# Routing tokens to experts during the graph stage: ranks and scatters in batches, expert tiles of 128 rows

### What is the reference?

```python
# N = 4096 tokens, D = 256, F = 1024, E = 8 experts, top K = 2; adj is 4096 x 4096 float32
mask = adj > 0
head = mask / max(sqrt(sum(mask * mask, -1)), 1e-12)
inc  = adj + head
x    = x + (inc @ layernorm(x)) / sum(inc, -1)            # the graph stage

flat = layernorm(x)
gates = softmax(flat @ router_w + router_b)
top_vals, top_idx = top_k(gates, 2);  top_vals /= sum(top_vals)
comb = one-hot of top_idx weighted by top_vals            # N x E
hidden = relu(flat @ w1[e] + b1[e])                       # F wide
x = x + sum_e comb[:, e] * (hidden @ w2[e] + b2[e])       # the expert stage
```

### What does the change do?

The two experts of a token are now found in the graph stage. Every batch of four token tiles gets its top two, its ranks (by products with a triangular matrix and with ones, added to a running base of each expert) and its places by small VectorE and TensorE steps that stand between those of the token tiles. The rows (two float16 halves, the first expert's one-hot, the gap of the logits and the token's number, 1088 bytes in all) are read back from a DRAM table into `pay`, and GpSimd scatters each of them twice by indirect DMA to `expert_rows`, in which every expert has a region of its own. The last four token tiles go in two pairs, from `pay_last`, with no trip through the first table. The inversion by one-hots, its tables and the gathers are gone.

The expert stage works on tiles of 128 rows, 64 without a condition and up to 7 more: SyncE reads a tile's row number and issues one DMA transpose straight from `expert_rows` into one of 16 slots of `x_t`, with a small load of the gate's data. ReLU's first half is done on ScalarE and the second on VectorE. GpSimd issues one indirect DMA a tile, once the one before has landed. The product of tile s stands before the second product of tile s - 1.

```diff
--- before.py
+++ after.py
...
-        TT = 2 * P
-        EXPERT_TILES = 2 * N // TT + E - 1
-        HALVES = 2 * EXPERT_TILES
-        LATE = 3
-        FULL_TILES = 2 * N // TT
-        EARLY = 4
-        SLOTS = 2 * NT
+        EXPERT_TILES = 2 * N // P + E - 1
+        FULL_TILES = 2 * N // P
+        XS = 16
+        BT = 4
+        REGION = N + P
+        TABLE_END = E * REGION
+        LATE = NT - BT
+        STEPS = 14
...
-        xtab = nc.dram_tensor("expert_inputs", [N, XROW // 2], U32, kind="Internal").ap()
-
-        logits = sb("logits", [P, NT, E], F32)
+        xtab = nc.dram_tensor("token_inputs", [N, D], U32, kind="Internal").ap()
+        xs = nc.dram_tensor("expert_rows", [TABLE_END + P, ROW], U32, kind="Internal").ap()
...
+        x_t = sb("x_t", [P, XS, 2 * DC, P], F16)
...
+        def parts(t, u, h):
+
+            if is_static(t) and t >= LATE:
+                return pay_last[:, t - LATE, :].bitcast(F16)[:, h * D:(h + 1) * D]
+            return xhl[:, u % 2, h, :]
+
         def experts_looped(eng, step):
 
 
             always = lambda s: ExitStack()
-            for s in range(3):
-                step(s, s % 2, always)
-            with eng.Fori(0, (FULL_TILES - 4) // 2) as i:
-                step(i * 2 + 3, 1, always)
-                step(i * 2 + 4, 0, always)
+            for s in range(XS):
+                step(s, s, always)
+            with eng.Fori(2, FULL_TILES // 8) as i:
+                for u in range(8):
+                    step(i * 8 + u, 8 + u, always)
             used = eng.value_load(tiles_used[0:1, 0:1], min_val=FULL_TILES, max_val=EXPERT_TILES)
             asked = lambda s: eng.If(used > s) if s >= FULL_TILES else ExitStack()
-            for s in range(FULL_TILES - 1, EXPERT_TILES):
-                step(s, s % 2, asked)
+            for s in range(FULL_TILES, EXPERT_TILES):
+                step(s, 8 + s % 8, asked)
             return asked
...
+            def take(s, r):
+                if not is_static(s) or s >= XS:
+                    sp.wait_ge(product1, (s - 7) * 2)
+                    sp.sem_inc(sp_waited, 1)
+                    sp.wait_ge(scattered, (s - 7) * 16)
+                    sp.sem_inc(sp_waited, 1)
+                row = sp.value_load(tile_row[0:1, bass.ds(s, 1)], min_val=0, max_val=TABLE_END)
+                sp.dma_start_transpose(x_t[:, r, :, :], xs[bass.ds(row, P), 0:D].bitcast(F16)).then_inc(x_landed[r], 16)
+                sp.dma_start(meta[:, r, :], xs[bass.ds(row, P), D:D + 10]).then_inc(x_landed[r], 16)
 
             sp.wait_ge(multiplied, GROUPS * NT)
             sp.wait_ge(w_stored, 16 * 2 * (E - 2))
...
+            load(0)
+            load(1)
...
+            sp.wait_ge(bases_ready, 1)
+            for e in range(E):
+                end = sp.value_load(base_i[0:1, e:e + 1], min_val=0, max_val=TABLE_END)
+                sp.dma_start(xs[bass.ds(end, P), :], pad_row[:]).then_inc(pads_written, 16)
+            sp.wait_ge(routed, 1)
+            sp.wait_ge(pads_written, 16 * (E + 1))
+            sp.wait_ge(row_scattered, 16 * 2 * NT)
+            for s in range(4):
+                take(s, s)
+            arrived(0)
+            arrived(1)
+            sp.wait_ge(xnT_psum, NT)
+            for b in range(2):
+                sp.wait_ge(x2_stored[b], 16 * (NT // 2))
+            sp.dma_start(b2_all.rearrange("p e d -> p (e d)"),
+                         b2.rearrange("(o e) d -> o (e d)", o=1).broadcast_to([P, E * D])).then_inc(b2_loaded, 16)
+            load(2)
+            for s in range(4, 8):
+                take(s, s)
+            load(3)
+            arrived(2)
+            for s in range(8, 12):
+                take(s, s)
+            load(4)
+            sp.wait_ge(w_parted, 4 * E)
+            sp.dma_start(w_hl[E - 1, 1].rearrange("p h w -> p (h w)"), w_parts[:].rearrange("p h w -> p (h w)")
+                         ).then_inc(w_stored, 16)
+            arrived(3)
+            for s in range(12, XS):
+                take(s, s)
+            load(5)
+            arrived(4)
+            load(6)
...
+            with sp.Fori(2, FULL_TILES // 8) as i:
+                for u in range(8):
+                    take(i * 8 + u, 8 + u)
...
-        def dve_routing(dve):
-            V = nc.vector
-            top_two(dve, NT - LATE, NT)
+            one = slice(0, 1)
             dve.wait_ge(multiplied, GROUPS * NT)
-            V.tensor_tensor(either[:].rearrange("p e t -> p t e"), chosen[:, 0, :, :], chosen[:, 1, :, :], ALU.add).then_inc(chosen_ready, 1)
-            V.tensor_tensor(gap[:], best[:, 1, :], best[:, 0, :], ALU.subtract).then_inc(gap_ready, 1)
...
-                V.tensor_tensor(half_hot[:, q % 2, :, :], spread(lanes_b[:, 0:HALVES].rearrange("p (o h) -> p o h", o=1), [P, QS, HALVES]),
-                                spread(slot_hi_i[:, js].rearrange("p (j o) -> p j o", o=1), [P, QS, HALVES]), ALU.is_equal
-                                ).then_inc(half_ready, 1)
-                dve.wait_ge(half_ready, q + 1)
-                V.tensor_tensor(half_val[:, q % 2, :, 0, :], half_hot[:, q % 2, :, :],
-                                spread(tok_hi[:, q * QS:(q + 1) * QS].rearrange("p (j o) -> p j o", o=1), [P, QS, HALVES]),
-                                ALU.mult).then_inc(half_hi_ready, 1)
-                V.tensor_tensor(lane_hot[:, q % 2, :, :], spread(lanes_b[:].rearrange("p (o h) -> p o h", o=1), [P, QS, P]),
-                                spread(slot_lo_i[:, js].rearrange("p (j o) -> p j o", o=1), [P, QS, P]), ALU.is_equal
-                                ).then_inc(hot_ready, 1)
...
+            dve.wait_ge(rank_read, 2 * (NT // 4 + 1))
+            V.tensor_copy(base_i[:], base[:]).then_inc(bases_ready, 1)
+            V.tensor_tensor(n_tok[one], base[one], region[one], ALU.subtract).then_inc(table, 1)
+            dve.wait_ge(table, 1)
+            V.tensor_scalar(n_pad[one], n_tok[one], float(P - 1), None, ALU.add).then_inc(table, 1)
+            dve.wait_ge(table, 2)
+            V.tensor_scalar(n_tiles_i[one], n_pad[one], 7, None, ALU.arith_shift_right).then_inc(table, 1)
+            dve.wait_ge(table, 3)
+            V.tensor_tensor_scan(tile_end[one], ones_row[one, 0:E], n_tiles_i[one], 0.0, ALU.mult, ALU.add).then_inc(table, 1)
...
                 pe.wait_ge(w_resident, e + 1)
-                pe.wait_ge(x_t_ready[u], both_halves(s, u))
+                pe.wait_ge(x_landed[r], landed(s, r))
+                wait(pe, relu_act, (s - 1) * 4)
                 for f in range(FC):
-                    if f % 2 == 0:
-                        wait(pe, relu_ready, (s - 1) * FC + f + 2)
-                    o = h_ps[:, f, :]
+                    if f == FC // 2:
+                        wait(pe, relu_dve, (s - 1) * 4)
+                    o = h_ps[:, u, f, :]
                     n = 0
                     for wh, xh in ((0, 0), (0, 1), (1, 0)):
                         for c in range(DC):
                             m = nc.tensor.matmul(o, w_res[:, bass.ds(e, 1), 0, wh, c * F + f * P:c * F + (f + 1) * P
                                                           ].rearrange("p o f -> p (o f)"),
-                                                 x_t[:, u, xh * DC + c, :], start=(n == 0), stop=(n == 3 * DC - 1))
+                                                 x_t[:, r, xh * DC + c, :], start=(n == 0), stop=(n == 3 * DC - 1))
                             n += 1
-                    if f % 2 == 1:
+                    if f % (FC // 2) == FC // 2 - 1:
                         m.then_inc(product1, 1)
...
+            def hidden(s, r):
+                u = r % 2
                 e = tile_e(act, s)
-                for f in range(part * FC // 2, (part + 1) * FC // 2):
-                    if f % 2 == 0:
-                        act.wait_ge(product1, s * (FC // 2) + f // 2 + 1)
-                    if f % (FC // 2) == 0:
-                        wait(act, h_lo_ready, (s - 1) * 2 + f // (FC // 2) + 1)
-                    nc.scalar.activation(h_f[:, f, :], h_ps[:, f, :], ACT.Relu, bias=b1s[:, bass.ds(e, 1), f],
-                                         scale=ch[:, bass.ds(e, 1)]).then_inc(relu_ready, 1)
-                    if f % (FC // 2) == FC // 2 - 1:
-                        act.wait_ge(relu_ready, s * FC + f + 1)
-                        if f < FC // 2:
-                            wait(act, product2, s - 1)
-                        fs = slice(f + 1 - FC // 2, f + 1)
-                        nc.scalar.activation(h_hl[:, u, 0, fs, :], h_f[:, fs, :], ACT.Copy).then_inc(h_hi_ready, 1)
...
+            def hidden(s, r):
+                u = r % 2
+                e = tile_e(dve, s)
+                dve.wait_ge(product1, s * 2 + 2)
+                wait(dve, h_hi_ready, s - 1)
+                if is_static(s) and s == 0:
+                    dve.wait_ge(scaled, 3)
+                for f in range(FC // 2, FC):
```

(229 more changed lines are left out.)

599 lines of the change are left out of this document (232 added, 367 removed).

### Where does the old version spend its time?

One profiled execution on the slowest core, in us unless ns is written; L12 is line 12 of the kernel. 1 busy time (PEld: TensorE's weight loads), 2 busy tenths in 40 slices (PEclk: granted clock), 3 DMA queues, 4 the chain that ended last, 5 costly groups with the idle time before them and its releaser, 6 DMA issues.

```text
span 1000.0 us, 22576 instructions
## 1 busy us (share of the span) xinstructions
PE 900.8 (90%) x6917; PEld 805.3 (81%) x6918; DVE 609.8 (61%) x1172; ACT 629.9 (63%) x1057; POOL 394.8 (39%) x340
## 2 busy tenths in 40 slices
PE   0689999999999999999997237999999999999994
PEld 0579998989989899998996125888888888888883
DVE  5768787887878878878778941334334333343331
ACT  5778778787777877778765104655565555555660
POOL 3402133221233212333124120666666666666643
PEclk9889999999999999999998558999999999999997
DMA  7754766566765567565434747554454544545432
GB/s 233 286 212 160 274 234 235 195 208 263 244 222 205 199 262 257 216 209 197 176 111 188 275 124 277 119 83 75 71 80 71 80 73 75 79 74 79 78 59 34
DMA packets 95688, 164.87 MB, mean 165 GB/s; under 512 B 48864, under 2 KB 82976, under 8 KB 87328
## 3 DMA queue, kind: packets, MB, share of 16 engines
q1 hardware_dynamic: 32944, 127.28, 35.2%
q0 software_dynamic: 13824, 19.18, 13.0%
q10 hardware_dynamic: 48880, 17.88, 7.4%
HBM read 119.88 MB, written 35.00 MB: 155 GB/s over the span
## 4 chain that ended last, share of the span: by engine, by line
PE 85%; DVE 7%; issue 3%; DMA 2%; ACT 2%; POOL 0%; POOLq 0%; DVEq 0%; ACTq 0%; SPq 0%
PE acc_ps L1241 22%; PE h_ps L497 19%; PE y_ps L512 18%; PE acc_ps L1246 12%; PE tr_ps L1226 11%; PE lg_ps L1270 1%; DMA w_resident<-split_weights 1%; ACT mask L844 1%; DVE lane_hot L413 1%; DVE adj_tiles L1046 1%; PE ep_ps L1261 1%; DVE stats L1014 1%; DMA x_gathered<-expert_inputs,g_idx 1%; DVE half_val L410 1%; DVE half_hot L406 1%
## 5 line engine op out<-in xcount | busy, mean ns | idle before, releaser
L1241 PE MATMUL acc_ps<-cur,inc_hi 128*128 128x512 f32 x1024 | 372.8, 401 | 2.6 <-DVE inc_lo L1061 2.6
L1246 PE MATMUL acc_ps<-cur,inc_lo 128*128 128x256 f32 x1024 | 292.5, 291 | 5.5 <-DVE inc_lo L1061 5.5
L551 ACT ACTIVATE h_f<-h_ps,b_scaled,relu_scale 128x256 f32<-128x256 f32 x288 | 142.9, 561 | 176.1 <-issue 94.9
L1241 PEld LDWEIGHTS acc_ps<-cur,inc_hi 128*128 128x128 f32 x1024 | 195.2, 191 | 41.3 <-DVE inc_lo L1061 3.0
L605 DVE TENSOR_TENSOR h_hl<-h_f,h_hl 128x1024 f16<-128x1024 f32 x72 | 88.2, 1226 | 225.0 <-ACT h_hl L558 225.0
L497 PE MATMUL h_ps<-x_t,w_resident 128*128 128x256 f16 x1728 | 199.4, 277 | 18.1 <-DMA x_t<-x_gathered 11.1
L1061 DVE TENSOR_TENSOR inc_lo<-tr_ps,inc_hi 128x1024 fp32r<-128x1024 f32 x128 | 156.1, 1219 | 96.2 <-ACT inc_hi L856 96.2
L497 PEld LDWEIGHTS h_ps<-x_t,w_resident 128*128 x1728 | 171.5, 99 | 40.3 <-issue 18.6
L1246 PEld LDWEIGHTS acc_ps<-cur,inc_lo 128*128 128x128 f32 x1024 | 196.2, 192 | 7.3 <-DVE inc_lo L1061 6.0
L512 PE MATMUL y_ps<-w_resident,h_hl 128*128 x1728 | 194.4, 273 | 0.0
L512 PEld LDWEIGHTS y_ps<-w_resident,h_hl 128*128 128x128 f16 x1728 | 168.9, 98 | 19.7
(11 more groups left out here) (133 smaller groups left out, 604.9 us busy)
## 6 DMA issues: line engine op xcount, KB each, us to landing
adj_tiles<-in_adj_dram SPq DMA_DIRECT2D x32, 2048.0 KB, 8.4
w_in<-in_L_ffn_w_dram SPq DMA_DIRECT2D x16, 1024.0 KB, 10.9
split_weights<-w_parts SPq DMA_DIRECT2D x16, 1024.0 KB, 8.7
w_resident<-split_weights SPq DMA_DIRECT2D x8, 2048.0 KB, 9.4
x_in<-in_x_dram SPq DMA_DIRECT2D x8, 512.0 KB, 5.4
x_res<-in_x_dram SPq DMA_DIRECT2D x32, 128.0 KB, 8.0
out_dram<-x ACTq DMA_DIRECT2D x32, 128.0 KB, 1.7
expert_inputs<-xhl ACTq DMA_DIRECT2D x32, 128.0 KB, 1.8
```

Of the source, the lines that this page charges most:

```text
L551: nc.scalar.activation(h_f[:, f, :], h_ps[:, f, :], ACT.Relu, bias=b1s[:, bass.ds(e, 1), f], scale=ch[:, bass.ds(e, 1)]).then_inc(relu_rea ...
L1241: return nc.tensor.matmul(acc, inc_hi[:, g % 2, j * P:(j + 1) * P], cur[:, jc, :, :].rearrange("p h d -> p (h d)"), start=(jc == 0), stop= ...
L1246: return nc.tensor.matmul(acc[:, 0:D], inc_lo[:, g % 2, j * P:(j + 1) * P], cur[:, jc, 0, :], start=False, stop=False)
```

### What were the times without the change?

| what | value |
|---|---|
| median time of 3 runs | 1002.08 us (999.84 to 1003.43) |
| the profiled execution: time, span | 1001.84 us, 1000.0 us |
| busy in the span: PE, DVE, ACT, POOL | 900.8, 609.8, 629.9, 394.8 us |
| share of the chain that ended last: PE, DVE | 85%, 7% |
| inc_lo on DVE from 100 to 500 us: instructions | 103 |
| inc_lo, one for each quarter of a token tile, mean | 1219 ns |
| h_hl on DVE, 128 x 1024, mean | 1226 ns |
| DMA share, 100 to 500 us; 680 to 800 us | 0.63; 0.49 |
| granted TensorE clock: 100 to 500 us; 550 to 590 us; 620 to 950 us | 1.00; 0.50; 1.00 |

### What was predicted before the run?

The prediction took TensorE as the limit in the graph and expert stages, waiting for the routing between them. Its terms summed as 1002 - 38 - 21 - 2 + 10 + 5 = 956 us, range 930 to 990.

### Faster or slower?

The edit cost 15.2% of the run time.

The changed kernel takes 1153.16 us (median of 4 runs, 1152.09 to 1156.54) against 1002.04 us: 1.152 times as long, 95% interval 1.1505 to 1.1538. It is slower by 151 us; 956 us was forecast.

A forecast was written before the change was run, and what follows sets the result against it.

The forecast's parts named there:

- 68 tiles at 5.24 us, 356 us: Expert stage: about 68 tiles of 128 rows at 5.24 us take 356 us instead of 377, 21 us less.
- The strongest other side: Expert stage: weight loads hold the first product; 6.03 us a tile, 54 us more, kernel about 1025 us; slower given 0.08.
- The work between the stages: Between graph and expert stage: routing, one-hots and gather go, so full-rate expert work starts 38 us earlier, at 570 us.
- The number of tiles: Expert stage: tiles of 128 rows halve some 1,000 padded rows, giving about 68 tiles.
- the tail: End of the kernel: one scatter instead of two, 2 us less.
- The graph stage: Graph stage: added small VectorE steps come in lumps larger than 0.75 us, giving 10 us of TensorE stalls.
- The scatter chain in the expert stage: Expert stage: each scatter waits for the last one's landing, 4.2 us plus 0.9 overhead, barely inside 5.24; 5 us more.

### Why was the prediction wrong?

**The main cause, outright.** 130 of the 151 us are there because TensorE's queue works out the weights' address of the first product from the expert's number (FUSED_REGOPS in the rows, two for three matmuls), at 124 ns for each address, and four addresses for six matmuls last 496 ns. With tiles of 256 rows this hid behind 654 ns of columns. With tiles of 128 rows the columns last 6 x 56 = 336 ns and the addresses set the pace, 87 ns a matmul, in twice as many matmuls per row. With the address made constant in this one product and all else left, the changed kernel took 1023.2 us instead of 1153.2; the same edit in the kernel before changed nothing (ratio 0.9994, interval 0.9980 to 1.0007). With half of the addresses constant it took 1041.7 us, which fits a price for each address that is hidden behind columns and not one in proportion. With 5 of 6 matmuls cut to 64 columns the first product still took 4.0 to 4.3 us behind every second product at full pace.

**The step that failed** is the term "68 tiles at 5.24 us, 356 us". It took the time of 48 matmuls of 256 columns and halved it with the columns. What measured: a first product of 4.18 us where 2.62 was assumed, a second of 2.79, and 0.9 us of gaps; the expert products took 549 us. Most of the gaps belong to the same cause. In the longer one, before the second product, the queue reads the expert's number (a load of 0.32 us and the steps around it); with the constant address in the first product alone the 0.7 us there was gone, and only 0.2 us before the first product stayed.

**The strongest other side** (128-column matmuls held by their weight loads, 71 ns as a floor, 1025 us) had the right product and the right direction, but not the cause and not the size. The 71 ns of the 78-column products was measured at the half clock (1.2 GHz), and it is no floor at the full one: the run with constant addresses had 56 ns for 128 columns, loads included. By these 56 ns, 78 columns at half the clock come to about 68 ns, an estimate, so most of the 71 were columns. The Trainium skill, "TensorE: Matmul & The Clock Gate", section "Back-to-back issue gap", gives about 81 ns for a sustained stream of load and matmul pairs at 128 columns, and about 56 ns for a matmul in isolation. By that rule the 87 ns would have looked like the array's own pace, 3.9 us a product. No trace here agrees with 81 ns as a limit of the array: without computed addresses a whole product of 48 pairs took 2.68 us, 56 ns a pair.

**The work between the stages** was forecast at 38 us less and measured at 34 less (68.0 to 33.6 us). The one-hots, the full-width routing and the gather are gone, as forecast, but the size came out in part by luck. The sum gave no time to what now fills most of the 33.6 us. SyncE reads a register (L320) for each of eight stores of padding rows (L321), and again (L310) for each of four transposes (L311) with their loads of the gate's data (L312), one behind the other for 21 us of the chain, until TensorE's first expert product starts:

```profile
573.15 0.47 SPq L320
...
574.11 0.37 SPq L321
...
584.40 1.31 SPq L311
...
593.58 0.43 SPq L312
594.22 9.34 PE h_ps L433 x95
```

**The number of tiles** (68) and **the tail** (2 us less; 3.2 measured) were right.

**The graph stage** was given 10 us of stalls and took 20 more. The direction was right, the size half. VectorE went from 323 to 361 us in 400 (the added steps and longer passes), and each group of four token tiles from 62.2 to 64.6 us. GpSimd's scatters push a split of the weights late, so that both halves run back to back and a VectorE pass of 1.3 us takes 4.4; with the split put ahead of them the passes were short again, but the stage gave back only 2.9 us. The Trainium skill, "SBUF — State Buffer", section "SBUF: two separate sides", describes a pair of ports that VectorE and GpSimd share and that one instruction holds to its end; the 4.44 us pass beside 4.27 us of GpSimd work agrees, though no run here tests the port by itself. What makes the other 17 us was not isolated.

**The scatter chain in the expert stage** (5 us, each output scatter waiting for the landing of the last) did not set the pace of the changed kernel, whose tile of 7.9 us leaves it room; the output's transfers landed in 3.8 us at the median, where 4.2 was taken. What the prediction put at nothing is the work of VectorE and ScalarE on each tile. With the addresses free, a loop over these two of 5.48 us sets the pace, and at each turn of the eight-tile program loop VectorE stands still for some 3 us more. The expert products then took 416 us, not 356: 373 us for 68 rounds of 5.48, about 22 for the five turns, and the rest at the stage's start and in other tiles. So even without its main cause the change would not have been faster: 1023 us, from +20 in the graph stage, -34 between the stages, +39 in the expert stage and -3 in the tail, against 1002.

### What carries over to other kernels?

Before tiles are made smaller, count what TensorE's queue does for each matmul, not only columns: an address that comes from a register costs queue time of its own, and it is free only as long as the columns behind it last longer. Look for the queue's rows (PEldq) beside the matmuls' line, since the tables of busy time leave them out. And when one matmul's time is halved, look at the loop through the other engines too, and at the turns of the program's own loop: here the next limit stood only 0.24 us above the old one.

### What did the runs show of the hardware that I had not expected?

- A computed address costs TensorE's queue 124 ns where its record shows 46 ns; six matmuls share four of them, so a product of 48 takes 4.2 us. At 109 ns a matmul the same computations cost nothing.
- 128-column float16 matmuls, each with a weight load of its own, ran at 56 ns a pair over 48 pairs (2.68 us) at the full clock of 2.4 GHz.
- With 5 of 6 matmuls at 64 columns the granted clock was 0.86 from 700 to 900 us, against 1.00 in the changed kernel, and the kernel was 13 us slower with less to stream; it is one run, and none shows what makes the clock fall. With the constant addresses it was 0.97.
- In that run the same first product took 4.0 to 4.3 us behind a second product at the full pace and 2.6 to 3.3 behind one slowed by the clock (36 and 30 cases).
- At the end of a loop of eight tiles VectorE's queue starts its next instruction 2.7 to 3.0 us after the branch, and 0.14 us after it in the loop of two tiles. With the tile at 7.9 us most of this was hidden; at 5.5 us it cost about 22 us in five turns.
